# Another order of the single operations between the second chunk's last down product and the ninth unit of attention

**Profile.** How to read it: one execution, slowest core, us unless ns; L and a number is a source line. 1 busy time by engine, 2 the same in 40 slices (tenths; PEclk the granted TensorE clock), 3 DMA queues, 4 the chain that set the end, 5 groups by cost and what they waited for, 6 DMA issues and landing times.

```text
span 889.5 us, 13305 instructions
## 1 busy us (share of the span) xinstructions
PE 876.2 (98%) x4747; PEld 706.7 (79%) x4747; DVE 549.3 (62%) x1463; ACT 473.8 (53%) x1188; POOL 238.5 (27%) x286
## 2 busy tenths in 40 slices
PE   8999999999998999999999999999999999999998
PEld 8788888888876878787878777787877788888886
DVE  7877463444788677777777777777776721232222
ACT  4333223335698778788788888887876200010000
POOL 3003022140325443534344434434340130000000
PEclk9999999999999899999999999999999999999999
DMA  9985311100201011101110111000015910000001
GB/s 312 353 347 213 142 31 51 57 1 0 75 12 64 21 49 48 43 6 49 48 48 1 48 49 49 13 36 27 28 68 226 427 61 1 0 35 14 1 1 47
DMA packets 17938, 69.00 MB, mean 78 GB/s; under 512 B 2128, under 2 KB 4336, under 8 KB 15056
## 3 DMA queue, kind: packets, MB, share of 16 engines
q1 hardware_dynamic: 17360, 67.08, 20.3%
q10 hardware_dynamic: 512, 1.07, 0.4%
HBM read 48.74 MB, written 19.40 MB: 77 GB/s over the span
## 4 chain that ended last, share of the span: by engine, by line
PE 91%; DVE 4%; ACT 3%; issue 1%; DMA 1%; POOL 0%; SPq 0%; ACTq 0%; POOLq 0%
PE bank L678 27%; PE bank L691 13%; PE bank L911 13%; PE bank L983 9%; PE bank L956 7%; PE bank L935 7%; PE bank L866 2%; PE bank L867 2%; PE bank L868 2%; PE bank L846 2%; PE bank L869 2%; PE bank L870 2%; PE bank L835 1%; PE bank L745 1%; DVE stat L1460 1%; DVE PR L1715 1%
## 5 line engine op out<-in xcount | busy, mean ns | idle before, releaser
L678 PE MATMUL bank<-XT,W 128*128 128x512 f32 x1056 | 251.1, 391 | 1.1 <-ACT XT L1132 0.8
L678 PEld LDWEIGHTS bank<-XT,W 128*128 128x128 f32 x1056 | 196.5, 188 | 42.5 <-issue 1.0
L1288 ACT ACTIVATE PR<-PR,low 128x512 f32<-128x512 f32 (+3 forms) x256 | 142.5, 558 | 54.9 <-DVE low L1704 54.4
L560 POOL TENSOR_TENSOR QF<-QF,SB 64x512 f32<-64x512 f32 x64 | 82.1, 1282 | 238.7 <-DVE SB L1688 236.2
L1158 ACT ACTIVATE S<-bank 128x512 f32<-128x512 f32 x44 | 26.3, 598 | 194.3 <-PE bank L678 194.3
L1704 DVE CUSTOM_DVE_ANT_0 PR<-bank,mask 128x512 f32<-128x512 f32 (+3 forms) x256 | 116.1, 485 | 21.6 <-PE bank L911 18.9
L1529 DVE TENSOR_TENSOR H<-bank,S 128x512 f32<-128x512 f32 x44 | 30.3, 689 | 150.2 <-PE bank L678 150.0
L691 PE MATMUL bank<-W,HH 128*128 128x512 f32 x352 | 109.6, 392 | 1.4 <-issue 1.4
L935 PE MATMUL bank<-ident,PR 128*128 128x128 f32 x640 | 101.6, 275 | 4.3 <-DVE PR L1715 4.0
L1299 ACT COPY PT<-bank 128x512 f32<-128x512 f32 (+1 forms) x192 | 93.6, 512 | 21.7 <-PE bank L935 21.0
L983 PE MATMUL bank<-WVO,OT 128*128 128x512 f32 x384 | 102.2, 403 | 0.0
(11 more groups left out here) (146 smaller groups left out, 1224.2 us busy)
## 6 DMA issues: line engine op xcount, KB each, us to landing
w_scratch<-W SPq DMA_DIRECT2D x11, 1536.0 KB, 7.3
W<-w_scratch SPq DMA_DIRECT2D x11, 1536.0 KB, 9.8
PV<-in_pair_v SPq DMA_DIRECT2D x16, 576.0 KB, 3.8
WF<-in_ffn_w SPq DMA_DIRECT2D x10, 768.0 KB, 13.8
PQ<-in_pair_q SPq DMA_DIRECT2D x16, 448.0 KB, 4.4
WF<-in_lora_j SPq DMA_DIRECT2D x10, 144.0 KB, 12.5
xres<-in_x SPq DMA_DIRECT2D x4, 256.0 KB, 5.5
xres<-in_x SPq DMA_DIRECT2D x1, 1024.0 KB, 16.0
```

The costliest lines, as they stand in the source:

```text
L560: nc.gpsimd.tensor_tensor(QF[r, h, :], QF[r, h, :], SB2[r, :], ALU.add).then_inc(s_qadd, 1)
L678: mm = pe.matmul(b[:], W[slot(j, n)][:, 2 * i + w, k * P:(k + 1) * P], XT[:, x, k, :], start=((k, w, x) == order[0]), stop=((k, w, x) == o ...
L1288: nc.scalar.activation(PR[u % 4][:, i:i + N], PR[u % 4][:, i:i + N], ACT.Exp, bias=low[:, u % 4, q:q + 1], scale=-1.0, accum_out=sums[:, u ...
```

**Timings so far.**

| | before |
|---|---|
| time, median of 3 runs | 890.26 us (890.13 to 891.53) |
| the profiled execution's own time | 891.28 us |
| its span | 889.5 us |
| PE busy | 876.2 us, 98% of the span |
| DVE busy | 549.3 us, 62% |
| ACT busy | 473.8 us, 53% |
| POOL busy | 238.5 us, 27% |
| share of PE in the chain of work that ended last | 91% (DVE 4%, ACT 3%) |

**Reference program.**

```python
x = x + 0.5 * ffn(layernorm(x))          # silu(gate) * up, then down; each weight with a rank-16 addition
x = x + mla(layernorm(x))
x = x + 0.5 * ffn(layernorm(x))

def mla(h):
    q = rmsnorm(h @ Wq_a, q_a_ln_w) @ Wq_b           # 32 heads, 128 plain + 64 rotary columns
    ckv = h @ Wkv_a                                  # 64 latent + 64 rotary columns
    kv = rmsnorm(ckv[..., :64], kv_a_ln_w) @ Wkv_b   # keys and values of each head
    q_pe, k_pe = rope(q_pe), rope(k_pe)
    scores = where(causal, qf @ kf.T * scale, min)
    return softmax(scores) @ v @ Wo
```

**Patch.** On PE, DVE and ACT the single calls of the written-out list stand in another order; on POOL the rotary weights of pair 3 come ahead of the rotations of queries 3, 4 and 5 and not behind them. DVE's `normalize(u)` is cut into `normalize_part(u, q)`, whose parts stand apart in the list, other operations between them; in the loop from unit 9 on the four parts follow each other as they did. No operation is added or left out. The diff, with the middle of ACT's list cut:

```diff
--- before.py
+++ after.py
@@ -586,10 +586,10 @@
                 rms(5)
                 rms(6)
                 rms(7)
+                rotary_weights(3)
                 rotate(3)
                 rotate(4)
                 rotate(5)
-                rotary_weights(3)
                 for u in STEPS:
                     for work, i in fills(u):
                         if work == "turn":
@@ -1035,13 +1035,13 @@
                 down_tile(0, 1, HT - 1, 0)
                 down_tile(0, 1, HT - 1, 1)
                 turn_probs(0, 0)
+                down_tile(0, 1, HT - 1, 2)
                 turn_probs(0, 1)
                 scores(3, 0)
+                down_tile(0, 1, HT - 1, 3)
+                scores(3, 1)
                 turn_probs(0, 2)
-                down_tile(0, 1, HT - 1, 2)
-                down_tile(0, 1, HT - 1, 3)
                 turn_probs(1, 0)
-                scores(3, 1)
                 scores(3, 2)
                 turn_latent_x(4)
                 turn_probs(1, 1)
@@ -1052,53 +1052,53 @@
                 project(5)
                 turn_latent_x(7)
                 values(0)
+                project(6)
                 turn_latents(4)
-                project(6)
+                turn_probs(2, 0)
+                project(7)
                 turn_latents(5)
-                project(7)
                 scores(4, 0)
-                turn_probs(2, 0)
+                turn_latents(6)
+                turn_probs(2, 1)
                 scores(4, 1)
-                turn_probs(2, 1)
+                scores(4, 2)
+                turn_latents(7)
                 turn_probs(2, 2)
-                turn_latents(6)
-                scores(4, 2)
                 scores(5, 0)
-                turn_latents(7)
-                turn_probs(3, 0)
                 scores(5, 1)
-                scores(5, 2)
-                turn_probs(3, 1)
-                turn_probs(3, 2)
                 query_tile(3, 0)
                 query_tile(3, 1)
+                scores(5, 2)
+                turn_probs(3, 0)
+                turn_probs(3, 1)
+                value_weights(0)
+                turn_probs(3, 2)
+                turn_probs(4, 0)
+                query_tile(4, 0)
                 values(1)
-                value_weights(0)
-                turn_probs(4, 0)
                 turn_probs(4, 1)
-                query_tile(4, 0)
+                query_tile(4, 1)
                 turn_probs(4, 2)
-                turn_probs(5, 0)
-                query_tile(4, 1)
-                turn_probs(5, 1)
-                turn_probs(5, 2)
                 scores(6, 0)
                 scores(6, 1)
+                turn_probs(5, 0)
                 scores(6, 2)
+                turn_probs(5, 1)
                 scores(7, 0)
+                scores(7, 1)
+                turn_probs(5, 2)
                 query_tile(5, 0)
                 query_tile(5, 1)
-                scores(7, 1)
                 scores(7, 2)
                 values(2)
                 scores(8, 0)
+                turn_probs(6, 0)
+                turn_probs(6, 1)
                 scores(8, 1)
-                turn_probs(6, 0)
-                scores(8, 2)
-                turn_probs(6, 1)
+                turn_probs(6, 2)
                 absorb(3)
                 value_weights(1)
-                turn_probs(6, 2)
+                scores(8, 2)
                 for u in STEPS:
                     for n in range(3):
                         if u < UNITS:
@@ -1354,71 +1354,71 @@
                 latent_inputs_hi(4)
                 probs_turned(1, 1)
                 latent_inputs_hi(5)
+                exponentials(3, 0)
                 probs_turned(1, 2)
-                exponentials(3, 0)
                 squares(4)
                 latent_inputs_hi(6)
+                exponentials(3, 1)
                 scaled(4)
                 squares(5)
                 latent_inputs_hi(7)
-                exponentials(3, 1)
+                exponentials(3, 2)
                 scaled(5)
-                exponentials(3, 2)
+                values_hi(0)
+                squares(6)
                 turned(4)
-                squares(6)
+                scaled(6)
+                squares(7)
                 turned(5)
-                values_hi(0)
-                squares(7)
-                scaled(6)
                 probs_turned(2, 0)
                 scaled(7)
+                turned(6)
+                turned(7)
+                exponentials(4, 0)
+                exponentials(4, 1)
+                exponentials(4, 2)
...
+                exponentials(7, 1)
+                swapped(5, 0)
                 queries_hi(4, 1)
-                swapped(5, 0)
-                exponentials(7, 1)
+                exponentials(7, 2)
                 swapped(5, 1)
-                exponentials(7, 2)
                 probs_turned(6, 0)
+                probs_turned(6, 1)
+                values_hi(2)
                 exponentials(8, 0)
+                probs_turned(6, 2)
+                absorbed(3)
+                value_weights(1)
                 exponentials(8, 1)
-                values_hi(2)
+                queries_hi(5, 0)
                 exponentials(8, 2)
-                value_weights(1)
-                absorbed(3)
-                queries_hi(5, 0)
-                probs_turned(6, 1)
-                probs_turned(6, 2)
                 queries_hi(5, 1)
                 for u in STEPS:
                     probs_turned(u - 2, 0)
@@ -1706,15 +1706,20 @@
                                                          low[:, u % 4, q:q + 1])
                 ins.then_inc(s_mx, 1)
 
+            def normalize_part(u, q):
+                if q == 0:
+                    dve.wait_ge(s_exp, 4 * (u + 1))
+                    nc.vector.reciprocal(recip[:, u % 4], sums[:, u % 4]).then_inc(s_rcp, 1)
+                    dve.wait_ge(s_rcp, u + 1)
+                i, N = SCORE[q][2], (q + 1) * P
+                ins = nc.vector.tensor_scalar(PR[u % 4][:, i:i + N], PR[u % 4][:, i:i + N],
+                                              recip[:, u % 4, q:q + 1], None, ALU.mult)
+                if q == QT4 - 1:
+                    ins.then_inc(s_norm, 1)
+
             def normalize(u):
-                dve.wait_ge(s_exp, 4 * (u + 1))
-                nc.vector.reciprocal(recip[:, u % 4], sums[:, u % 4]).then_inc(s_rcp, 1)
-                dve.wait_ge(s_rcp, u + 1)
-                for q in range(4):
-                    i, N = SCORE[q][2], (q + 1) * P
-                    ins = nc.vector.tensor_scalar(PR[u % 4][:, i:i + N], PR[u % 4][:, i:i + N],
-                                                  recip[:, u % 4, q:q + 1], None, ALU.mult)
-                ins.then_inc(s_norm, 1)
+                for q in range(QT4):
+                    normalize_part(u, q)
 
             def values_lo(pb):
                 dve.wait_ge(s_othi, pb + 1)
@@ -1773,65 +1778,83 @@
                 residual_tile(0, 1, 1)
                 late_stats(4)
                 late_stats(5)
+                residual_tile(0, 1, 2)
+                some_stats(1, 4, 2)
+                late_stats(6)
                 row_max(3, 0)
-                some_stats(1, 4, 2)
-                residual_tile(0, 1, 2)
+                latent_norm(4)
                 residual_tile(0, 1, 3)
-                latent_norm(4)
                 latent_norm(5)
-                late_stats(6)
                 late_stats(7)
                 latent_inputs_lo(4)
                 some_stats(1, 6, 2)
                 latent_inputs_lo(5)
                 latent_norm(6)
                 latent_norm(7)
-                normalize(2)
+                row_max(3, 1)
                 latent_inputs_lo(6)
-                row_max(3, 1)
+                normalize_part(2, 0)
+                normalize_part(2, 1)
+                normalize_part(2, 2)
                 keys(4)
+                row_max(3, 2)
                 latent_inputs_lo(7)
-                row_max(3, 2)
+                normalize_part(2, 3)
+                normalize_part(3, 0)
                 keys(5)
-                normalize(3)
+                normalize_part(3, 1)
+                values_lo(0)
                 split_turned(4)
-                split_turned(5)
-                values_lo(0)
                 keys(6)
                 row_max(4, 0)
+                split_turned(5)
                 keys(7)
                 row_max(4, 1)
                 row_max(4, 2)
                 split_turned(6)
                 split_turned(7)
+                normalize_part(3, 2)
+                normalize_part(3, 3)
+                normalize_part(4, 0)
+                normalize_part(4, 1)
+                normalize_part(4, 2)
+                normalize_part(4, 3)
+                rotary(3, 0)
                 row_max(5, 0)
                 row_max(5, 1)
-                row_max(5, 2)
-                normalize(4)
-                rotary(3, 0)
                 rotary(3, 1)
                 rotary_sines(3)
```

(83 more changed lines are left out.)

**Estimate beforehand.** It took TensorE, busy for 98% of the span, as the bound: 3.30 us of stop and 2.9 us of clock, together 6.2, less 1.3 us of new waits, about 5 us; predicted 885.3 us, range 882.6 to 888.8.

**Effect.** About level: a run takes 0.24% less time than it did.

The kernel after takes 888.63 us (888.24 to 888.98, 15 runs) against 890.60 us (890.04 to 891.56, 15 runs) measured beside it: a ratio of 0.9976, 95% interval 0.9969 to 0.9984. It is faster by 2.0 us, where 5 us had been forecast.

A forecast was written before the change was run, and what follows sets the result against it.

The forecast's parts named there:

- That the stretch is bound by TensorE and its saving reaches the end: Whole kernel: TensorE busy for 98% of the span, never idle behind the stretch, so its saving reaches the end undiminished.
- the whole stop of 3.30 us before the transposes of unit 7's probabilities: TensorE stood 3.30 us for VectorE's normalization of unit 7; all of it was counted as won.
- 2.70 us from the clock, where 2.9 were forecast: Low granted clock around and behind that stop, 0.87 and 0.79: at most 3.4 us to win, 2.9 us taken.
- the right sign: Whole kernel: faster by over 0.2%, chance 0.80; within 0.2%, 0.13; slower by over 0.2%, 0.07.
- The normalization was to be ready 2.5 to 3 us earlier: VectorE's normalization of unit 7 in the new order: ready 2.5 to 3 us earlier relative to the work.
- the 4.7 us by which GpSimd had stretched the two normalizations: Normalizations of units 7 and 6: excess 3.1 + 1.6 = 4.7 us under GpSimd, half or more expected to go.
- The cost forecast: TensorE's earlier asking for unit 4's scores and queries 3: waits of 0.3 to 1 us, sum 1 to 2.
- The four parts: Unit 7's normalization: first two parts ahead of the rotary sines, the other two with operations reading PSUM between them.

The follow-up runs named there:

- early half alone: The changed order up to the scores of unit 6, the kernel before's order from there on, with GpSimd's move: 892.52 us, ratio 1.0022 to the kernel before.
- late half alone: The kernel before's order up to the scores of unit 6, the changed order from there on, with GpSimd's move: 889.07 us, ratio 0.9984 to the kernel before.

**Why the prediction missed.**

**That the stretch is bound by TensorE and its saving reaches the end: right.** The same output product started 2.73 us earlier in the trace after, and the span was 2.6 us shorter.

**The step that failed: that the new order takes away the whole stop of 3.30 us before the transposes of unit 7's probabilities, and costs 1.3 us of waits elsewhere.** In the trace of the kernel after 1.13 us of that stop stayed, so 2.17 us were won, and the new waits and delays cost 2.0 us. With 2.70 us from the clock, where 2.9 were forecast, that is 2.9 us in place of 4.9. The spans of the two traces differ by 2.6 us and the medians by 2.0: the traced execution of the kernel before (891.28 us) is one of its longer group, and the shorter group lies near 890.2 us, about 1.3 us below.

**Behind that step stood a reading that the runs refute: that VectorE's normalization of unit 7 was the one thing that held TensorE there.** The prediction took the releaser that the trace named for the 3.30 us stop, and looked at no other list. Three engines' lists held TensorE in nearly the same place:
- VectorE's normalization, 4.38 us long because GpSimd's rotary additions ran at the same time. With it alone moved ahead of GpSimd's start it took 1.27 us, and TensorE still stood 2.75 us, with the low clock; the kernel took 892.4 us against 890.4.
- ScalarE's copies of unit 6's probabilities, which stood behind a copy that waits for GpSimd. They are what TensorE waited for in that run; in the kernel before they ended only 0.9 us ahead of the normalization.
- GpSimd's rotary weights of pair 3, behind the rotations. With only this call put back in the kernel after, TensorE stood 2.54 us at the queries numbered 6, the clock fell in six of 11 executions, and the kernel took 892.2 us against 890.2.

The change moves the last two as well. The prediction had not counted on that: that the forecast came out with the right sign is in this part luck.

**The main cause of the measured gain** is that the three lists no longer hold TensorE in one long stop, so that its clock does not fall: the stop shrinks from 3.30 to 1.13 us, no wait is longer than 1.18 us any more, and the granted clock stays at 1.00 in place of 0.87 and 0.79, which gives back 2.70 us in the traces. TensorE's stops as a whole hardly shrank, from 4.7 to 4.4 us. What the clock gives back in the executions of the kernel before near 890.2 us was not traced; if their difference to the longer ones is the clock's, it is 2.70 - 1.3 = about 1.4 us, an estimate from the two groups of times. Three short moves (the normalization ahead of the rotary sines, two copies ahead of the copy of the queries, the rotary weights ahead of the rotations), made alone in the kernel before, took it to 888.0 us against 890.2, as much as the whole change's 2.0 us. How far each is needed is not shown equally well. The weights are isolated, by the run that puts only them back. The copies and the normalization are not: the run with the normalization alone moved lacked the weights' move too, and the run with the change's early half alone, which has the weights' move and a stop of 3.29 us for the normalization, lacked the copies' move too. For these two the releasers in the traces speak.

**Why the stop did not vanish.** The normalization was to be ready 2.5 to 3 us earlier relative to the work, which would already have left 0.3 to 0.8 us of the 3.30. TensorE started the transposes at 287.87 us in place of 288.45, 0.6 us earlier by the trace's time and 2.2 us earlier relative to TensorE's other work, which itself came 1.6 us later. About a third of the 4.7 us by which GpSimd had stretched the two normalizations went, not half: unit 7's multiplications fell from 4.38 to 2.60 us, but unit 6's went from 2.86 to 3.09. The first of unit 6's, 1.40 us under GpSimd in place of 0.29, also delayed the values subtraction; TensorE waited 0.76 us for it, and VectorE then 1.49 us for TensorE. On this the Trainium skill's "SBUF — State Buffer", section "Who interferes with whom", says that VectorE's `tensor_scalar` can take a port pair that GpSimd uses too, and that the one that issues second is blocked whole. The traces agree that one waits for the other: single multiplications that take 0.29 and 0.48 us alone took 1.40 and 1.56, each ending within 0.3 us behind the end of GpSimd's additions. Which of the two issued first they do not tell: the records begin within 0.02 us of each other (276.18 and 276.20 us, 286.25 and 286.26).

**The cost forecast, 1 to 2 us of new waits, with 1.3 in the sum, was 2.0 us.** The places were partly right: 1.18 us before the queries numbered 3, 0.37 and 0.20 us around unit 4's scores. The other two, 0.76 and 0.42 us, weren't foreseen. None was long enough for the clock to fall, as forecast. The early half of the change, which makes the first three, brings no gain by itself: alone it took 892.5 us against 890.4, while the late half alone took 889.1.

**The four parts** were forecast to help by letting other operations in between. They do no measurable good in unit 7: with its normalization in one piece at the place of the first part the kernel took 888.9 us, against 888.6 of the change in other rounds; TensorE's 1.13 us stop went, and 0.95 and 0.47 us came elsewhere. What else could still be won there is open: in each kernel of this stretch one wait or another of 0.9 to 1.8 us stayed on TensorE, at another operation each time. Whether this is a floor set by VectorE's and ScalarE's work, or only the next misplaced call, no run here settles.

**What to carry to other kernels.**

The releaser that a trace names for a wait is the last one only; before pricing its removal, look in every engine's list for what the waiting operation and the next few behind it need, and when each of these ends, as if the first were gone. Here moving the named one alone gave nothing and the three together 2.2 us. An operation that needs nothing from a slow partner should not stand in a list behind one that waits for it. Where long stops lower the clock, several short waits cost less than one long one of the same sum: here 4.4 us of stops in seven pieces cost about 3 us less than 4.7 us in four, one of them 3.30. And look whether the traced execution is a common one: here it was of the longer group of the kernel before, and the traces promised 0.6 us more than the medians gave.

**What the runs showed of the hardware that was not expected.**

- How long a stop lowered TensorE's clock. In the traces with stops of 3.30, 3.29, 2.75 and 2.54 us the granted clock fell from 1.00 to between 0.66 and 0.87 in the ten-microsecond windows around, and matmuls of one size started 0.43 us apart in place of 0.23 (2.4 to 1.2 GHz). Where the longest stop was 1.74, 1.53 or 1.18 us it stayed at 1.00. No stop between 1.74 and 2.54 us occurred in a trace. The Trainium skill's "TensorE: Matmul & The Clock Gate", section "What's actually happening", says that the array runs at 1.2 GHz when idle and gets 2.4 GHz by activity; these rows agree.
- The same order of operations does not always lower the clock. With the 2.54 us stop five of 11 executions list a mean clock of 1.000 and took 890.4 to 891.1 us, six 0.998 and 892.2 to 892.6 us; the early half alone lists 1.000 in two of 11, the kernel before in one of 51.
- What a fall cost. In the kernel before the clock fell while TensorE stood, about 2.3 us after the stop began, and stayed low for 6.8 us; that cost 2.70 us on top of the 3.30 us stop. In the run with the 2.54 us stop it fell about 0.5 us after TensorE had started again and stayed low for some 3.4 us, for about 1.4 us of time.
- GpSimd's own operations nearly kept their length when they met VectorE's multiplications: 2.74 us for two additions under unit 7's normalization before, 2.60 where no such multiplication ran beside them. Nearly all of the stretching fell on VectorE's multiplications. VectorE's minima, which read PSUM, took the same 0.68 us beside GpSimd.
